# Order of VectorE's work in an attention loop: the low halves of z before the next batch's statistics

**Profiler page.** The page is one execution under the profiler, slowest core; times in us unless marked ns, Lnnn a source line. Parts: engine busy times, 40 slices in busy tenths (PEclk is TensorE's granted clock), DMA queues, the critical chain, the costliest instruction groups (busy, mean ns, idle before and its releaser), DMA issues.

```text
span 202.6 us, 4063 instructions
## 1 busy us (share of the span) xinstructions
PE 193.7 (96%) x1354; PEld 159.4 (79%) x1354; DVE 130.4 (64%) x462; ACT 119.9 (59%) x216; POOL 42.8 (21%) x63
## 2 busy tenths in 40 slices
PE   7899999998899999999799999999999999999991
PEld 3899999994369969879669879789689699756651
DVE  1454444437636487999996787796836624569893
ACT  3454433335776676797299295493591798279430
POOL 2000000001412356274542622340100200020000
PEclk9999999999999999999999999999999999999999
DMA  5563530000000520708335034003005000004336
GB/s 149 124 150 70 121 70 7 0 0 2 2 3 0 115 40 3 144 14 81 78 78 81 0 78 79 0 0 78 2 16 65 0 2 3 0 0 151 127 124 206
DMA packets 34216, 11.46 MB, mean 57 GB/s; under 512 B 27128, under 2 KB 34136, under 8 KB 34200
## 3 DMA queue, kind: packets, MB, share of 16 engines
q1 hardware_dynamic: 33510, 10.61, 25.2%
q10 hardware_dynamic: 690, 0.65, 1.0%
HBM read 3.48 MB, written 3.06 MB: 32 GB/s over the span
## 4 chain that ended last, share of the span: by engine, by line
PE 71%; DVE 13%; POOL 4%; issue 4%; ACT 3%; DMA 3%; SPq 1%; DVEq 1%; POOLq 0%; ACTq 0%
PE bank L588 20%; PE bank L456 17%; PE bank L572 5%; PE bank L571 5%; PE bank L573 5%; PE bank L620 4%; PE bank L409 3%; PE bank L607 2%; DVE z L1059 2%; PE bank L608 2%; POOL h_halves L371 2%; DMA ht_halves<-h_halves 1%; DMA zt<-z_split 1%; POOL ln_rstd L397 1%; PE bank L426 1%
## 5 line engine op out<-in xcount | busy, mean ns | idle before, releaser
L588 PE MATMUL bank<-z,e 128*128 128x129 f32 (+1 forms) x576 | 68.1, 276 | 0.0
L588 PEld LDWEIGHTS bank<-z,e 128*128 128x128 f32 (+1 forms) x576 | 66.7, 190 | 0.9
L795 ACT ACTIVATE e<-bank,shift_c 128x746 f32<-128x746 f32 x48 | 42.4, 882 | 29.1 <-PE bank L573 26.8
L571 PE MATMUL bank<-zt 128*128 128x373 f16 x94 | 30.3, 322 | 1.3 <-DMA zt<-z_split 1.3
L572 PE MATMUL bank<-zt 128*128 128x373 f16 x96 | 30.9, 322 | 0.1
L573 PE MATMUL bank<-zt 128*128 128x373 f16 x96 | 30.9, 322 | 0.0
L847 ACT ACTIVATE g<-bank,fc_bias 128x374 f32<-128x374 f32 x32 | 15.7, 574 | 10.9 <-PE bank L608 10.9
L745 ACT ACTIVATE y<-bank,bias_c 128x373 f32 (+1 forms) x16 | 9.1, 572 | 20.1 <-PE bank L456 20.1
L391 POOL TENSOR_TENSOR ln_rstd<-ln_var,minus_half 128x6 f32<-128x6 f32 x8 | 10.9, 1358 | 43.8 <-DVE ln_mean L1022 43.8
L923 DVE BATCH_NORM_STATS2 bn<-y (+1 forms) x16 | 8.8, 548 | 17.1 <-ACT y L745 17.1
L810 ACT ACTIVATE n<-h,ln_off,ln_rstd 128x128 f32<-128x128 f32 x48 | 19.2, 482 | 0.0
(11 more groups left out here) (144 smaller groups left out, 308.7 us busy)
## 6 DMA issues: line engine op xcount, KB each, us to landing
out<-r SPq DMA_DIRECT2D x7, 256.0 KB
xin<-in_x SPq DMA_DIRECT2D x8, 160.0 KB
out<-r SPq DMA_DIRECT2D x7, 117.0 KB
xin<-in_x SPq DMA_DIRECT2D x8, 74.4 KB
xin<-in_x SPq DMA_DIRECT2D x16, 32.0 KB
fc_rows<-in_L_ffn_fc_w SPq DMA_DIRECT2D x1, 256.0 KB, 3.2
out<-r ACTq DMA_DIRECT2D x1, 256.0 KB
xin<-in_x SPq DMA_DIRECT2D x8, 29.2 KB
```

The lines of the kernel that those rows point to most:

```text
L571: nc.tensor.matmul(dst, w_hi_z, zt[:, par, 0, 0:NP], start=True, stop=False)
L588: last = nc.tensor.matmul(o_ps[:, par, j * (C + 1):(j + 1) * (C + 1)], e[0:rows, k, tile_cols(i):tile_cols(i) + P], z[zu][0:rows, k, :], s ...
L795: nc.scalar.activation(e[:, i, 0:T].rearrange("p (a n) -> p a n", a=2), s_bufs[i % 3 if b >= 2 else i % 2], ACT.Exp, bias=shift_c[:, :]).t ...
```

**Timings so far.**

- Time, median of 3 runs (lowest to highest): 204.66 us (204.17 to 205.22)
- The profiled execution: its own time / span: 204.47 us / 202.6 us
- PE busy: 193.7 us (96% of the span)
- DVE busy: 130.4 us (64%)
- ACT busy: 119.9 us (59%)
- POOL busy: 42.8 us (21%)
- Granted TensorE clock, mean: 1.0

**Reference program.**

```python
# x (8, 750, 80); 5 taps of context, so 746 frames per batch, 128 channels
y = relu(gather(x, 5 taps) @ W.T + b)
h = (y - mean(y, (0, 1))) * rsqrt(var(y, (0, 1)) + eps) * gamma + beta
z = layernorm(h)
h = h + softmax(z @ z.T, axis=2) @ z
n = layernorm(h)
# Haar transform of n, a two-layer GELU network on the low band, inverse transform
h = h + haar_ffn(n, fc1_w, fc1_b, fc2_w, fc2_b)
```

**Change tried.** In stage b, `split_lo(b + 1)` is issued ahead of `first_stats(b + 2)` and `first_moments(b + 2)` on VectorE, not behind them. Stages 0 and 1 take their statistics elsewhere, stage 6 has none left to take and stage 7 forms no z, so the order differs only in stages 2 to 5. No instruction is added or removed.

```diff
                     form_z(b + 1, 1 - u)
                 if not (late_h or last):
                     second_offsets(b - 1)
+                if not last:
+                    split_lo(b + 1, 1 - u)
+                if not (late_h or last):
                     if not (isinstance(b, int) and b + 2 >= B):
                         first_stats(b + 2)
                         first_moments(b + 2)
-                if not last:
-                    split_lo(b + 1, 1 - u)
                 if isinstance(b, int) and b == 1:
```

**Predicted.** TensorE, nearly gapless from about 84 to 191 us, was taken as the bound, so only its wait could be won: 204.66 - 1.26 = 203.4 us, the tail moving along. Predicted 203.45 us, range 202.8 to 204.5 us.

**After the run.** New time over old: 0.9951, so close to no change.

| | before | after |
|---|---|---|
| Time, median of 15 runs each | 204.91 us | 203.84 us |
| Lowest run | 204.17 us | 202.95 us |
| Ratio after / before, 95% interval | | 0.9951 (0.9938 to 0.9963) |
| The profiled execution: its time / span | 204.47 / 202.6 us | 203.31 / 201.4 us |
| PE's waits for the transposes of z, 80 us to the end | 1.3 us | 0.2 us |

One of the 15 runs before took 399.79 us; the ratio leaves it out and compares the means of the others, so it is not exactly the quotient of the two medians. The ratio is a gain of 0.49%, or 1.00 us of 204.66 us (0.76 to 1.27 us).

The account below looks back on a forecast made before the run.

Parts of the forecast that it names:

- only stage 2 matters: TensorE's one wait for transposed halves, 1.26 us ahead of batch 3's scores, is in stage 2; no later stage waits for them.
- the subtractions would move from 95.24 us to about 93.1 us: Stage 2, VectorE: ahead of batch 4's statistics, the two low-half subtractions run from about 93.1 to 94.1 us.
- the first transpose would be issued near 93.7 us and the wait go entirely, with 0.9 us to spare: Stage 2: issue near 93.7, not 95.83 us; scores ready at 97.8 us, TensorE free at 98.69 us, so 1.26 us goes.
- from first issue to scores it takes 4.12 us: Stage 2: first transpose issue to batch 3's scores keeps its old length, 99.95 - 95.83 us.
- the later stages only trade one standstill for another: Stages 3 to 5: VectorE stands 1 to 2 us ahead of its subtractions; closing work perhaps 0.5 us later, with slack.
- The size: Whole kernel: 204.66 - 1.26 = 203.4 us; chances 0.58 faster by over 0.5%, 0.36 within, 0.06 slower by over 0.5%.

**Why the prediction was nearly right: one wait went, less the part that another queue kept.**

The main cause: TensorE waited 1.26 us in one place, ahead of the scores of batch 3, for the transposed halves of z. The change cut this wait to 0.20 us, and everything behind it moved up with it. The new order in stages 2 and 4 alone gave a ratio of 0.9925 (0.9901 to 0.9948) and left no such wait; the new order in stages 3 and 5 alone gave 0.9996 (0.9980 to 1.0013) and kept a wait of 1.07 us.

- **That only stage 2 matters: right.** The list of TensorE's waits had one entry for the transposes of z, of 1.3 us, and no other stage's order could shorten it. With the new order in stages 3 and 5 alone no gain was left; that stage 4 gives none is read from the list of waits, as no run changed it by itself.
- **That the subtractions would move from 95.24 us to about 93.1 us: right.** They began at 92.96 us. The high halves came just ahead of them in the kernel after, at 92.75 us (92.23 + 0.52) and 93.52 us (93.00 + 0.52), so VectorE's order could hardly have won more.
- **That the first transpose would be issued near 93.7 us and the wait go entirely, with 0.9 us to spare: wrong.** It was issued at 94.61 us. The sum took the end of the first subtraction as the only thing that the issue waits for. SyncE issued in the program's order, and two transposes of h stood ahead; the second held SyncE from 92.06 to 94.56 us, and the first of z followed 0.05 us behind it. In the kernel before, these issues ended at 93.43 us and so looked harmless; with 1.30 us for the second one, as there, they would have ended at 93.36 us (an estimate, 92.06 + 1.30) and been harmless. The issue came 0.9 us later than predicted, which used up the 0.9 us to spare and left 0.20 us of the wait: that so little was lost is owed to this margin, not foreseen. With the transposes of z of batch 3 put first on SyncE, they were issued at 93.51 us and the wait was gone, as the prediction had it; TensorE went on to the scores at 98.42 us without a gap. The time, 0.9938 (0.9918 to 0.9958) of the kernel before, is not clearly under the 0.9951 (0.9938 to 0.9963) of the change. So the 0.20 us is seen in one trace of each kernel, and not in the times.
- **That from first issue to scores it takes 4.12 us: right.** It took 4.19 us (98.80 - 94.61).
- **That the later stages only trade one standstill for another: right.** The prediction said 1 to 2 us of standstill and closing work some 0.5 us later. The traces show 0.98, 1.66 and 1.77 us in stages 3, 4 and 5, and the closing work of stage 3 (the finished batch's Haar sums and what follows them) 0.36 us later against TensorE. It cost nothing, since VectorE waits for TensorE later in the stage in any case (0.73 us before, 0.36 us after).
- **The size.** The prediction took off 1.2 to 1.26 us. The traces give 1.06 us for the wait, and the times give 1.00 us (0.76 to 1.27 us, from the interval of the ratio); this interval also holds the whole 1.26 us. The time of 203.84 us lies in the range of 202.8 to 204.5 us. The gain, 0.49%, falls just within 0.5%, to which the forecast gave a chance of 0.36; it had given 0.58 to more than 0.5%, and the interval of the gain (0.37% to 0.62%) holds both.

**What to carry to other kernels.**

When work is moved earlier, its gain is capped by the wait that it ends, here 1.26 us of TensorE though the work came 2.28 us earlier. Before taking the whole wait off, look at each in-order queue between the moved work and the waiter, and at what stands in it just ahead: an entry that ended with 2.40 us to spare in the old trace was the last releaser in the new one. A standstill put on an engine that waits for the bottleneck once per stage can be absorbed by that wait: here 0.36 us of delay came out of a wait of 0.73 us. Even a little more did no harm in one run: with the transposes of z first on SyncE, VectorE's second reciprocal of stage 3 came 0.40 us behind the start of TensorE's next scores, in place of 0.20 us, and TensorE still did not wait. How much more it could bear is not shown.

**What the runs showed of the hardware that was not expected.**

The second issue of a transpose of h in this stage took 1.30 us in the kernel before, 2.49 us after, 2.16 us with the new order in stages 2 and 4 alone and 2.01 us in stages 3 and 5 alone; all other issues of transposes of h took 1.21 to 1.33 us. In each of these traces one instruction-load packet started on the DMA engines while this issue ran or just before it: at 93.0 to 93.2, 92.0 to 92.2, 93.4 to 93.6 and 92.4 to 92.6 us. Where nothing was being issued at that time (z first on SyncE), the issues that followed took 1.21 and 1.29 us.

The packet may be what lengthens an issue. For it speaks the last transpose of z, near 151 us: its issue took 2.04 to 2.45 us in all five traces, the kernel before included, and in the kernel before such a packet started at 152.2 to 152.4 us, while it ran (151.6 to 153.7 us). Against it, the packet in the kernel before fell into the issue of the transpose of h too, and that took 1.30 us; and with stages 3 and 5 alone another started at 107.8 to 108.0 us, and the issue that began at 107.92 us took 1.26 us. No run isolates it, so this stays open.

The Trainium skill's page "Runtime: NRT & Kernel Launch", section "Instruction fetch mechanics", says that each sequencer refills its instructions in blocks of 16 KiB over a DMA queue of its own. The traces agree on the size for one of the two queues of that kind, with 8 packets and 0.13 MB, about 16 KB each; the packets named above are of this queue. The other carried 8 packets with 0.07 MB, about half that size each.
